# Layer 0's expert choice: four, three and three experts ahead of the expert blocks, the rest inside the blocks' steps

### What does this kernel compute?

```python
def _L0_ffn_ref(x, Ws, bs, W1, b1, W2, b2):
    N = B * S                                   # 1024
    k = int(CAPACITY_FACTOR * N / E)            # 128 tokens for each expert
    xf = x.reshape(N, D)
    route_prob = jax.nn.softmax(xf @ Ws + bs, axis=-1).T
    route_vals, routes = jax.lax.top_k(route_prob, k)
    xin = xf[routes]
    h = jax.nn.gelu(jnp.einsum('ekd,edf->ekf', xin, W1) + b1[:, None, :])
    out = jnp.einsum('ekf,efd->ekd', h, W2) + b2[:, None, :]
    out = out * route_vals[..., None]
    final = jnp.zeros((N, D), dtype=x.dtype).at[routes.reshape(-1)].add(out.reshape(-1, D))
    return final.reshape(B, S, D)
```

### Which lines change?

The one-hots of experts 0 to 3 and the picks and lists of experts 0 to 2 stay ahead of the blocks. The one-hots of expert j+4, the pick of j+3 (TensorE, last in its step) and the list of j+3 (VectorE, last in its step) go into step j. Of the 28 unread matmuls between and behind the picks 12 remain: 4 behind the second pick, 8 behind the third. The loops of the steps are unrolled. The wait for all lists ahead of the blocks becomes one for list j in the output part of block j.

```diff
-        def steps(eng, nb, first, last, step):
-            turns = (nb - 3) // 4
-            for j in range(first, 2):
+        def steps(nb, first, last, step):
+            for j in range(first, last):
                 step(j, j % 2, lambda d, j=j: 0 <= j + d < nb)
-            with eng.Fori(0, turns) as t:
-                for p in range(4):
-                    step(2 + 4 * t + p, p % 2, lambda d: True)
-            for j in range(2 + 4 * turns, last):
-                step(j, j % 2, lambda d, j=j: 0 <= j + d < nb)
...
                 if ok(-2):
                     combine(j - 2, p)
+                if 0 <= j < E8 - 3:
+                    pick(j + 3)
...
                 if due(j - 1):
                     dve.wait_ge(S("combined"), j - 1)
+                dve.wait_ge(S("indices"), j + 1)
...
                 if ok(-1):
                     outputs(j - 1, 1 - p)
+                if 0 <= j < E8 - 4:
+                    hots(j + 4)
+                if 0 <= j < E8 - 3:
+                    chosen(j + 3)
...
-            for e in range(E8):
+            def pick(e):
                 pe.wait_ge(S("pick_step"), e + 3)
...
-                if e >= 2:
-                    unread(pe, 3, 4)
-            unread(pe, 3, 4)
+            for e in range(3):
+                pick(e)
+                if e > 0:
+                    unread(pe, 3, 4 * e)
             pe.wait_ge(S("sums_clear"), 1)
-            pe_blocks(pe, M0)
+            pe_blocks(pe, M0, pick)
...
-            for e in range(E8 + 1):
-                if e < E8:
-                    hots(e)
+            for e in range(4):
+                hots(e)
                 if e > 0:
                     chosen(e - 1)
-            dve.wait_ge(S("indices"), E8)
-            dve_blocks(dve, link, M0)
+            dve_blocks(dve, link, M0, hots, chosen)
```

More of the change, by code:

```diff
@@ L682, in expert, with pe_blocks @@
             return j
-        def pe_blocks(pe, m):
+        def pe_blocks(pe, m, pick):
             n0 = m.before
@@ L736, in step @@
                     combine(j - 2, p)
-            steps(pe, m.nb, -1, m.nb + 2, step)
+                if 0 <= j < E8 - 3:
+                    pick(j + 3)
+            steps(m.nb, -1, m.nb + 2, step)
         def act_blocks(act, m):
@@ L751, in step, with dve_blocks @@
                     hidden(j, p)
-            steps(act, m.nb, -1, m.nb + 1, step)
-        def dve_blocks(dve, link, m):
+            steps(m.nb, -1, m.nb + 1, step)
+        def dve_blocks(dve, link, m, hots, chosen):
             n0 = m.before
@@ L796, in step @@
                     outputs(j - 1, 1 - p)
-            steps(dve, m.nb, -1, m.nb + 1, step)
+                if 0 <= j < E8 - 4:
+                    hots(j + 4)
+                if 0 <= j < E8 - 3:
+                    chosen(j + 3)
+            steps(m.nb, -1, m.nb + 1, step)
         def pe_logits(pe, k, router, E, tiles=range(B)):
```

### What did one profiled run look like?

One profiled execution on the slowest core, in us unless ns is written; L12 is line 12 of the kernel. 1 busy time (PEld: TensorE's weight loads), 2 busy tenths in 40 slices (PEclk: granted clock), 3 DMA queues, 4 the chain that ended last, 5 costly groups with the idle time before them and its releaser, 6 DMA issues.

```text
span 814.1 us, 15710 instructions
## 1 busy us (share of the span) xinstructions
PE 710.9 (87%) x6190; PEld 419.3 (52%) x6190; DVE 441.4 (54%) x1182; ACT 285.3 (35%) x478; POOL 293.0 (36%) x326
## 2 busy tenths in 40 slices
PE   6799952898999788999889799988998998999894
PEld 3355631585455434566545446644663564565452
DVE  5567568665444588565566545545416434443442
ACT  3133320013333362444325334422532542552452
POOL 7222130203221142332157423116625742652762
PEclk9999985999999999999979989989999999999997
DMA  7910052005000000000011440001211211211222
GB/s 143 309 54 2 2 172 61 21 7 206 2 2 1 2 0 1 1 2 2 1 50 37 120 133 2 2 27 36 51 46 25 50 34 35 47 39 37 44 43 72
DMA packets 43759, 39.03 MB, mean 48 GB/s; under 512 B 11648, under 2 KB 34720, under 8 KB 43560
## 3 DMA queue, kind: packets, MB, share of 16 engines
q1 hardware_dynamic: 37240, 26.88, 11.5%
q0 software_dynamic: 5120, 10.50, 5.8%
q10 hardware_dynamic: 1328, 0.66, 0.3%
HBM read 30.75 MB, written 7.27 MB: 47 GB/s over the span
## 4 chain that ended last, share of the span: by engine, by line
PE 72%; DVE 14%; DMA 5%; issue 5%; POOL 2%; ACT 1%; SPq 0%; DVEq 0%; POOLq 0%; ACTq 0%
PE psum L1648 9%; PE psum L1671 9%; PE psum L551 8%; PE psum L509 8%; PE psum L1658 5%; PE psum L573 4%; PE psum L498 4%; PE psum L466 2%; PE psum L585 2%; PE psum L712 2%; PE psum L594 2%; PE psum L1213 1%; DVE scr L932 1%; DVE scr L898 1%; PE psum L534 1%
## 5 line engine op out<-in xcount | busy, mean ns | idle before, releaser
L292 POOL TENSOR_TENSOR scr<-KT,hmask 128x512 f32<-128x512 f32 x64 | 67.7, 1064 | 158.9 <-PE psum L551 63.6
L409 DVE TENSOR_REDUCE Mp<-psum 128x8 f32<-128x1024 f32 x64 | 78.5, 1226 | 64.5 <-PE psum L509 27.9
L316 ACT ACTIVATE scr<-psum 128x1024 f32<-128x1024 f32 x64 | 65.5, 1023 | 120.5 <-PE psum L551 44.7
L466 PE MATMUL psum<-fill,identb 128*128 128x512 bf16 x374 | 95.0, 398 | 0.0
L1513 DVE COPY scr<-psum 128x512 f32<-128x512 f32 x64 | 44.3, 692 | 88.5 <-PE psum L1658 88.5
L551 PE MATMUL psum<-Qa,scr 64*128 64x128 f32 x1024 | 74.0, 284 | 0.0
L509 PE MATMUL psum<-scr 64*128 64x512 f32 x256 | 72.1, 640 | 0.0
L551 PEld LDWEIGHTS psum<-Qa,scr 64*128 64x128 f32 x1024 | 63.4, 189 | 15.6 <-issue 10.4
L1658 PEld LDWEIGHTS psum<-ident,scr 128*128 128x128 f32 x304 | 31.8, 140 | 58.5 <-issue 57.6
L1377 POOL DMA_INDIRECT yb_d<-scr,tok x44 | 43.2, 983 | 36.4 <-ACT scr L1330 31.7
L466 PEld LDWEIGHTS psum<-fill,identb 128*128 128x128 bf16 x374 | 36.7, 103 | 37.9 <-issue 7.6
(11 more groups left out here) (352 smaller groups left out, 1225.7 us busy)
## 6 DMA issues: line engine op xcount, KB each, us to landing
big<-in_L_ffn_W SPq DMA_DIRECT2D x2, 2048.0 KB, 9.3
big<-in_L_ffn_W SPq DMA_DIRECT2D x8, 512.0 KB, 9.7
big<-in_L_ffn_W SPq DMA_DIRECT2D x1, 4096.0 KB, 13.6
b1r<-in_L_ffn_b SPq DMA_DIRECT2D x1, 2048.0 KB, 10.5
scr<-yb_d SPq DMA_DIRECT2D x6, 256.0 KB, 3.1
xn_d<-xn SPq DMA_DIRECT2D x2, 512.0 KB, 3.2
scr<-ya_d SPq DMA_DIRECT2D x4, 256.0 KB, 3.1
yb_d<-scr,tok POOLq DMA_INDIRECT x44, 2.3
```

Of the source, the lines that this page charges most:

```text
L292: pool.tensor_tensor(Km[:, i % 2, c, :, :], KT[:, c, i, :].unsqueeze(1).to_broadcast([P, HV, P]), hmask4[:, :].unsqueeze(2).to_broadcast([ ...
L316: act.activation(PT[i % 2][:, c, :], pair(weights_unit(i, c)), ACT.Exp, scale=SCALE).then_inc(S(f"exp{c}"), 1)
L409: dve.tensor_reduce(Mp[:, HC * c:HC * c + HC, DH:DH + 1], pair(scores_unit(i, c)).rearrange("p (j k) -> p j k", j=HC), AX.X, ALU.max, nega ...
L466: pe.matmul(bank[b], identb[:, :], spareb, start=True, stop=True)
```

### How fast was the old version?

| what | value |
|---|---|
| time, median of 3 runs | 818.32 us (817.91 to 822.01) |
| the profiled execution's own time | 815.83 us |
| its span | 814.1 us |
| PE busy | 710.9 us (87%) |
| DVE busy | 441.4 us (54%) |
| ACT busy | 285.3 us (35%) |
| POOL busy | 293.0 us (36%) |
| chain that ended last | PE 72%, DVE 14%, DMA 5%, issue 5% |

### Faster or slower?

Run time went down by 0.66%.

| | kernel before | with the change |
|---|---|---|
| median | 819.14 us (817.91 to 822.01, 6 runs) | 812.93 us (810.38 to 814.64, 6 runs) |
| ratio | | 0.9934, 95% interval 0.9909 to 0.9959 |
| profiled execution, its span | 815.83 us, 814.1 us | 812.77 us, 811.0 us |

The kernel became faster by 0.66%, which is 5.4 us by the ratio (3.4 to 7.5 by its interval) and 6.2 us between the medians. The two profiled executions lie only 3.1 us apart. The traces tell where the gain is and how much of it they can vouch for.

What follows compares the result with a forecast made beforehand. VectorE's one-hots were taken to bound the choice, TensorE the later blocks. A start 5.4 us earlier less 4.0 us given back in the steps made 1.4 us gained of 818.3: 817.0 us, range 813.8 to 820.2.

Steps and rivals of the forecast that it cites:

- What bounds the stretch: Where the change acts, VectorE's one-hot groups, each 1.56 us after the last, bound the choice; later TensorE bounds the blocks.
- The earlier start, 5.4 us: Ahead of the blocks: 6.2 us removed, eight unread matmuls take 2.6 us and not 1.75; first block at about 146.0.
- The first gathers come soon enough: At the first block's earlier start, about 146.0 us: its gather is issued soon enough for that.
- What the steps give back, 4.0 us: Inside the steps: added one-hots, list and pick cost 0.5, 1.8, 0.9, 0.4 and 0.4 us in steps 0 to 4.
- The pick, 0.40 us a step: Inside the steps on TensorE: each pick adds 0.40 us, about all that steps 3 and 4 pay.
- The way to a slower kernel, a low clock in the first steps: First two or three steps: fewer unread matmuls leave TensorE's clock low, 3 us more, 820.2 us; chance of slower 0.07.
- The loops: In the blocks' steps: unrolling the loops should give nothing that shows.

Runs made afterwards that it cites:

- a second trace: The change once more, unchanged, beside the kernel before on the same chip: 812.38 us against 817.96 us, ratio 0.9922.
- the late order: Kernels that keep the late first block, all eight experts chosen ahead: the kernel before, its control, unrolled steps alone, fewer unread matmuls alone; measured ratios 0.9984 to 1.0014.
- the early one: Order with the early first block, here the change and its repeat against the kernel before: ratios 0.9934 and 0.9922.

### Why was the prediction wrong, and what the cause is?

The prediction was 817.0 us with a range of 813.8 to 820.2, no difference by the half per cent bound. The kernel took 812.93 us, 0.66% faster than 819.14. The main cause of the gain is that the first expert block no longer waits for all eight experts' lists: it starts 5.74 us earlier (its first tokens are copied 10.22 us behind VectorE's first instruction on the experts' counts and not 15.96; 8.93 in a second trace), and only 2.11 us (2.21) of that are given back in the blocks' steps. From the counts to the addition of layer 0's sum to x, called the stretch here, that leaves 49.71 us (48.52) against 53.34. With the work inside the steps left out, the blocks took 37.38 us exactly as before, behind the same early start. The unrolled loops by themselves measured a ratio of 0.9984 and left the stretch at 53.34 us. Cutting the 16 unread matmuls by itself measured 0.9986 and made the stretch 1.8 us longer. Both intervals include 1.

- *What bounds the stretch*: right. VectorE's one-hots paced the choice, and TensorE paces the blocks once it also combines.
- *The earlier start, 5.4 us*: right in sum, by two errors that cancelled. The prediction took away four groups of one-hots, 6.2 us; the last pick ahead of the blocks moved up by 7.3 us. TensorE doesn't wait for the fourth group either, which makes five groups or 7.8 us, and four unread matmuls at the low clock held that pick back by 0.5. And it put the eight unread matmuls at 2.6 us; they held the chain for 3.43 us in the first trace, with the clock mostly at 1.2 GHz. In a second trace they took 2.38 us on the timeline, against 3.57 in the first. That the sum came out near 5.7 is luck.
- *The first gathers come soon enough*: right in the first trace. In the second, where the block started earlier still, the transpose of the second expert's tokens waited 0.54 us for its gather.
- *What the steps give back, 4.0 us*: this is the step that failed, a term of the sum about twice too large (2.11 us measured). Predicted were 0.5, 1.8, 0.9, 0.4 and 0.4 us; measured were 0, 1.17, 0.41, 0.27 and 0.25. In the first step VectorE's one-hots fit under ScalarE's activation and TensorE's transposes (the copy started 0.11 us after the transposes ended). The prediction took the idle time just before the copy in the second step, 0.17 us, for VectorE's slack in the first step too; there the kernel before had 1.41 us. In the second step it charged the one-hots and the list, 1.57 us, in full and more. VectorE had 0.45 us of idle time in that step, the copy started 1.40 us after the transposes had ended, and the step paid 1.17.
- *The pick, 0.40 us a step*: mis-sized. The duration was read from a row at 145.03 us, where the clock was granted 0.62 on average (0.34 us at full clock), and as if nothing overlapped. In the steps the pick holds the chain for 0.18 us and lengthens a step by about 0.25. With the one-hots left out of the steps but picks and lists kept, 0.72 us were given back in all, so the one-hots were 1.39 of the 2.11 us.
- *The way to a slower kernel, a low clock in the first steps*: didn't happen here; the granted clock was 1.00 from 147 us on. The mechanism exists: with the unread matmuls cut as in the change but all experts chosen ahead, the clock was 0.50 from 151 to 159 us and the stretch took 1.8 us more.
- *The loops*: right, nothing in the stretch.

With the right sizes the sum would have been 5.7 - 2.1 = 3.6 us, and 4.8 in the second trace: 814.7 and 813.5 us, of which the first still lies inside the predicted range. The change measured 6.2 us between the medians (5.4 by the ratio, 3.4 to 7.5) and, measured again, 5.6 (6.4 by the ratio, 3.9 to 8.9). So between one and two and a half us of the medians come on top that nothing in the stretch explains. Outside of it, the spans of kernels that compute the same varied by 3.9 us, 760.8 to 764.7 in the late order and 761.3 and 762.5 in the early one. In 29 executions of the kernel before, the time fell by 4.2 us for each 0.01 of mean granted clock; beside them the change had 0.9509 and they 0.9476, and by that line (an estimate) 1.4 us of the 5.6 go with the clock. In another measurement, with the one-hots left out of the steps, the medians showed less than the stretch, 3.8 us against 5.9. All this fits chance outside the stretch, but it is argued and not shown, and a small gain outside stays possible.

The Trainium skill, in "TensorE: Matmul & The Clock Gate", Part 1, holds that "the default state is throttled, and activity releases the throttle." The traces agree: with all experts chosen ahead and the unread matmuls cut, the granted clock went from 0.95 to 0.50 while TensorE was busy 0.73 of 4 us, against 1.00 in the change, where the blocks followed the unread matmuls at once.

### What carries over to other kernels?

Of a list of equal preparations, only those that the first consumer needs belong ahead of it; what the others cost inside the pipeline is read step by step, from all of an engine's idle time in that very step (1.41, 0.45 and 1.49 us here), not from the idle time before one instruction. Taking away matmuls that only keep the clock up made the stretch 1.8 us longer where a gap followed; where the blocks followed at once, the clock stayed up. A trace of the clock tells which of the two a kernel has. Where a stretch differs by 4 us and the rest of the span by as much from execution to execution, trust the stretch for the cause and many interleaved runs for the size.

### What did the runs show of the hardware?

- The same eight unread matmuls behind the same work took 3.57 us in one execution and 2.38 in another, by when the clock rose. The first block started 1.29 us earlier in the second.
- In 29 executions of one kernel the time ran from 814.14 to 824.03 us, and the mean granted clock from 0.955 to 0.937; the correlation of the two is -0.90.
- TensorE's granted clock was 0.95 from 147 to 149 us and 0.50 from 149 to 159 with the unread matmuls cut and all experts chosen ahead. TensorE was busy 0.35 us of the first two. The first two hidden activations then stood 4.54 us apart and not 3.13.
- In that run TensorE was busy 2.84 us from 151 to 155 us at 0.50, and with the change 2.74 us from 147 to 151 us at 1.00: nearly the same work, and the two levels of the clock.
- A pick of eight matmuls of five columns, 0.34 us long in the timeline at full clock, took 0.18 us of the chain between two other groups.
- Outside the stretch the same instructions varied by 3.9 us between executions of kernels that have the late order and no other difference but the unrolled steps (760.8 to 764.7 us).
